# A tokeniser, attention and mixture-of-experts layer on one core: unread TensorE products at the start of each second pass and in the lead-in, transposes of the second maxima one step sooner, first values ahead of the next batch's first embedding slots

## The diff under test

TensorE gets products that nobody reads: `idle(count)` multiplies the identity with a 128x192 weight into the PSUM bank `psO`, which is free then. One is put between the two score steps of n = 1, two behind the transposes of `h` at n = 0, four and seven around the transposes of `h` in the lead-in. The second maxima's transposes go from n = 1 to n = 0. In batch 0 the four first embedding slots of batch 1 come behind the two `values` and not ahead of them. Products, operands and order of everything else stay.

```diff
 H_AT = 0
+FILLED_SCORES = (1, 1)
+FILLS_H = 2
 QK_STEPS = {2: 0, 3: 1, 5: 2}
-LATE_ROWS_AT = 1
+LATE_ROWS_AT = 0
...
+            def idle(count):
+                for _ in range(count):
+                    nc.tensor.matmul(psO[:, 0:D], ident, wp[:, 0, :], start=True, stop=True)
...
                         else:
                             tail[x](i - 1, i)
+                    if g == 0 and is_first(i):
+                        for slot in range(B_SLOTS):
+                            embed(bt, slot)
...
                     for s in range(2):
+                        if (n, s) == FILLED_SCORES and bt is not None:
+                            idle(1)
                         j = 2 * (n // TILES) + s
                         p = pair_free(i, b_unit(i, n, s))
...
                     if n == H_AT and bt is not None:
                         pe.wait_ge(h_in, bt + 1)
                         transposes(h, hraw, hT_full)
+                        if not is_first(i):
+                            pe.wait_ge(osb_in, i * QUADS)
+                        idle(FILLS_H)
...
             pe.wait_ge(preset, PRESETS)
+            idle(4)
             pe.wait_ge(h_in, 1)
             transposes(h, hraw, hT_full)
+            idle(7)
             for g in range(QUADS):
                 products(0, g)
-            for slot in range(B_SLOTS):
-                embed(1, slot)
             attention(0, 1, 2)
```

More of the change, by code:

```diff
@@ L1474, in group @@
                         last.then_inc(full, 1)
-                def idle(count):
-                    for _ in range(count):
-                        nc.tensor.matmul(psO[:, 0:D], ident, wp[:, 0, :], start=True, stop=True)
                 def turn(*half):
```

## The computation

```python
# x: (8, 3, 512, 192); everything is float32
def tok(xyz, freq_bands, W):                      # Fourier features, then one large product
    xb = 2.0 * jnp.pi * xyz[..., None] * freq_bands            # 6 bands
    feat = jnp.concatenate([jnp.sin(xb), jnp.cos(xb)], axis=-1).reshape(b, n, -1)   # 6912 features
    return jnp.einsum('bnf,of->bno', feat, W)                  # (8, 512, 192)

def attn(x):                                      # 12 heads of 16
    q, k, v = split(x @ w_qkv.T + b_qkv)
    a = softmax(einsum('bhnd,bhmd->bhnm', q, k) * 16 ** -0.5)
    return einsum('bhnm,bhmd->bhnd', a, v).reshape(b, n, c) @ w_proj.T + b_proj

def ffn(x):                                       # 8 experts, the two best of each token, capacity 1280
    ...                                           # rms norm, silu(g) * u, weighted sum of the two

h = tok(x); h = layernorm(h + attn(h)); out = layernorm(h + ffn(h))
```

## The kernel as it stood

| | |
|---|---|
| time, median of 3 runs | 1430.66 us (1428.27 to 1432.7) |
| the profiled execution's own time | 1430.32 us |
| its span | 1428.5 us |
| TensorE matmuls busy | 1327.4 us (93%) |
| VectorE busy | 917.8 us (64%) |
| ScalarE busy | 803.8 us (56%) |
| mean granted TensorE clock | 0.964 |

### Profiler output for the unedited kernel

The page is one execution under the profiler, slowest core; times in us unless marked ns, Lnnn a source line. Parts: engine busy times, 40 slices in busy tenths (PEclk is TensorE's granted clock), DMA queues, the critical chain, the costliest instruction groups (busy, mean ns, idle before and its releaser), DMA issues.

```text
span 1428.5 us, 24404 instructions
## 1 busy us (share of the span) xinstructions
PE 1327.4 (93%) x8638; PEld 1104.7 (77%) x8638; DVE 917.8 (64%) x1615; ACT 803.8 (56%) x1207; POOL 289.9 (20%) x326
## 2 busy tenths in 40 slices
PE   7989999999999999999999999998988999999990
PEld 7979848875885788488668847874568999999990
DVE  7336645863784587458548745856874677677764
ACT  6635475556547644664574475536354666666653
POOL 0000000130022004001300310033054344344344
PEclk9989989999999999999999999999898999999996
DMA  7722002011101201120121112003015555455336
GB/s 264 220 38 44 23 18 53 13 46 47 46 6 58 51 22 45 38 54 0 45 57 35 40 29 50 4 24 76 10 73 195 111 113 101 93 109 117 58 49 187
DMA packets 84818, 95.11 MB, mean 67 GB/s; under 512 B 24061, under 2 KB 67765, under 8 KB 83722
## 3 DMA queue, kind: packets, MB, share of 16 engines
q1 hardware_dynamic: 66378, 76.20, 19.0%
q0 software_dynamic: 15584, 15.81, 6.9%
q10 hardware_dynamic: 2784, 2.18, 0.5%
HBM read 46.21 MB, written 28.85 MB: 53 GB/s over the span
## 4 chain that ended last, share of the span: by engine, by line
PE 75%; DVE 11%; ACT 6%; issue 4%; DMA 1%; ACTq 1%; POOL 0%; DVEq 0%; POOLq 0%; SPq 0%
PE tokacc L1221 33%; PE psG L1905 13%; PE side L1337 4%; PE psY L1915 4%; ACT pr L1096 4%; PE pair L1309 3%; PE pair L1350 3%; PE tokacc L1282 3%; DVE mx L713 3%; PE psY L1919 2%; PE psT L1890 2%; PE pair L1243 2%; PE pair L1297 2%; DVE early L532 2%; DVE den L579 1%
## 5 line engine op out<-in xcount | busy, mean ns | idle before, releaser
L1221 PE MATMUL tokacc<-wk,early 128*128 128x192 f32 x3456 | 598.4, 331 | 11.9 <-ACT early L1031 10.4
L1221 PEld LDWEIGHTS tokacc<-wk,early 128*128 128x128 f32 x3456 | 561.7, 191 | 48.6 <-issue 34.5
L713 DVE TENSOR_REDUCE mx<-pair 128x2 f32<-128x1024 f32 x168 | 198.1, 1218 | 69.1 <-PE pair L1309 65.8
L1020 ACT ACTIVATE early<-early,fb 128x1024 int32<-128x1024 f32 x96 | 109.8, 1144 | 164.6 <-PE tokacc L1221 164.6
L1096 ACT ACTIVATE pr<-pair 128x1024 f32<-128x1024 f32 x168 | 161.4, 1045 | 67.8 <-PE pair L1350 67.7
L532 DVE SCALAR_TENSOR_TENSOR early<-early,fb 128x1024 f32<-128x1024 f32 x96 | 122.7, 1278 | 115.4 <-ACT early L1020 114.7
L1905 PE MATMUL psG<-zz,w13h 128*128 128x256 f32 x960 | 168.7, 283 | 0.0
L2163 POOL DMA_INDIRECT token_sums<-ysb,zin x80 | 130.3, 1629 | 180.9 <-DVE ysb L2073 134.9
L1031 ACT ACTIVATE early<-early 128x1024 f32<-128x1024 f32 x112 | 113.6, 1014 | 60.8 <-DVE early L549 60.7
L1905 PEld LDWEIGHTS psG<-zz,w13h 128*128 128x128 f32 x960 | 136.2, 189 | 0.0
L1905 PE MATMUL psG<-zz,w13l 128*128 128x256 f32 x640 | 128.0, 281 | 0.0
(11 more groups left out here) (259 smaller groups left out, 1677.3 us busy)
## 6 DMA issues: line engine op xcount, KB each, us to landing
early<-in_x SPq DMA_DIRECT2D x16, 512.0 KB, 3.7
slot_rows<-pr SPq DMA_DIRECT2D x4, 1940.0 KB, 21.4
zin<-slot_rows SPq DMA_DIRECT2D x40, 194.0 KB, 2.4
early<-in_w SPq DMA_DIRECT2D x4, 1536.0 KB, 7.0
w13r<-in_w SPq DMA_DIRECT2D x4, 1536.0 KB, 7.1
wk<-in_wtok SPq DMA_DIRECT2D x9, 576.0 KB, 9.7
qx<-high SPq DMA_DIRECT2D x156, 32.0 KB, 2.0
kx<-high SPq DMA_DIRECT2D x156, 32.0 KB, 2.0
```

What stands on the lines that cost most here:

```text
L713: nc.vector.tensor_reduce(mx[x][:, t, k:k + n + 1:n], p[:, :, :], AX.X, ALU.max, negate=True).then_inc(left[place(i, unit(i, ("a", u)))[0] ...
L1020: nc.scalar.activation(feat[:, a, :].bitcast(I32), xt[:, c:c + 2, :].rearrange("p c n -> p (c n)"), ACT.Copy, scale=fb[:, f:f + 1]).then_i ...
L1221: last = nc.tensor.matmul(tokacc[:, t, 0:D], feat[:, slot % RING_F, m * SEQ + t * P:m * SEQ + (t + 1) * P], wk[:, kt, :], start=(slot == 0 ...
```

## Measured

Change in run time: -1.2%.

The changed kernel takes 1414.95 us (1412.05 to 1416.29, 4 runs) where the kernel before takes 1431.68 us (1428.27 to 1434.38, 4 runs): a ratio of 0.9882, 95% interval 0.9855 to 0.9909. The profiled execution took 1415.01 us, with a span of 1413.2 us and a mean granted clock of 0.975 (0.964 before).

What follows compares the result with a forecast made beforehand. TensorE (93% busy) was taken to set the end, its clock to cost time at the start of second passes. Gains of 15.5 + 3.5 + 3 - 1 = 21 us gave 1410 us, range 1404 to 1419 us.

Steps and rivals of the forecast that it cites:

- the clock in the second passes: Start of the second passes: if the fill holds the clock, five passes each give back about 3.1 us, 15.5 us together.
- the path of the moved transposes: Second passes: the transposes leave the path at n = 1, 0.5 us in each of seven passes, 3.5 us together.
- the lead-in: Lead-in: fills cover waits, products take about 4.5 not 6.8 us, first values fill the 1.50 us wait; 3 us counted.
- unread products that overrun the waits: Where the fill is longer than the waits: its overhang may take back 1 us in all.
- The price of a fall: Second pass, first scores of n = 1 to third weighing: 11.5 us at half clock, 8.4 at full, about 3.1 us.
- The rival way to a slower kernel: Second passes: clock falls anyway, unread products and transposes overrun waits by about 1 us a pass, 1438 us; slower 0.03.

## Review

### Why the prediction was right in the second passes and wrong ahead of and behind them

The prediction said 1410 us within 1404 to 1419 us; 1414.95 us was measured, inside the range. Of the 21 us that it forecast 16.7 us came. Its sum had four terms: the clock in the second passes (15.5 us), the path of the moved transposes (3.5 us), the lead-in (3 us), and 1 us taken off for unread products that overrun the waits. The first two held: for batches 0 to 5 they make 18.5 us, and 18.9 us were measured. The lead-in did not, and the last batch, which was not in the sum, took 3.9 us back in the trace.

**Main cause.** TensorE's granted clock no longer falls to 0.50 (1.2 GHz) at the start of the second passes. Before, TensorE waited there 1.25 us for the first exponentials and 0.41 us for the next (0.29 us in batch 0), and in the trace the clock was down in five passes of seven; in the changed kernel it is at 1.00 in all seven. Against a pass with a fall the changed kernel gains 3.4 to 4.6 us, against the one where the clock had stayed up 0.4 us. The six batches together gain 18.9 us between the first and the last of their transposes of `h`, more than the whole 15.3 us between the two spans.

**The clock's 15.5 us were put down to the whole fill; either part of it is nearly enough.** The prediction filled the wait with two unread products and the moved transposes together, one more unread product between the next scores, and did not ask what each does alone. The runs did (falls and waits are of one trace each; a ratio is against executions of the kernel before taken alongside, so it is not the quotient of the times in the table):

| what was changed | wait for the first exponentials, then the next | falls in seven second passes | time and ratio to the kernel before |
|---|---|---|---|
| nothing | 1.25 and 0.41 us | 5 | 1431.68 us |
| only the transposes moved into the wait | 0.82 and 0.41 us | 1 | 1418.55 us, 0.9896 (0.9867 to 0.9925) |
| transposes and new lead-in, no unread products in the passes | 0.82 and 0.42 us | 1 | 1413.47 us, 0.9870 (0.9852 to 0.9887) |
| only the unread products in the passes | 0.60 us and none | 0 | 1420.74 us, 0.9925 (0.9907 to 0.9944) |
| the whole change | 0.17 us and none | 0 | 1414.95 us, 0.9882 (0.9855 to 0.9909) |

So the gains of the two parts do not add up. Without the unread products in the passes the kernel was not measurably slower than with them (1413.47 and 1414.95 us); what they add in the traces is the last fall of seven, about 3 us, which these times do not show. How the transposes do it stays open: they are work of TensorE in the middle of the wait, they shorten what is left of it from 1.25 to 0.82 us, and in moving they also take 0.6 us from between the scores and the weighing behind it. The Trainium skill, "TensorE: Matmul & The Clock Gate", Part 4, PE-mode transpose, says of the transpose mode that it "doesn't count as PE-busy the same way"; the traces show neither whether these transposes run in that mode nor whether they count, only that with them in the wait five falls became one.

The step from a wait to a fall of the clock is not a certainty. With the same waits of 1.25 and 0.41 us the clock fell in five passes and held in two, and with 0.82 and 0.42 us it fell in one of seven, once in batch 0 and once in batch 6.

**The price of a fall** was put at 3.1 us, from the same stretch of work in a pass with and without one (11.5 and 8.4 us). From batch to batch it measured 129.66 - 126.58 = 3.1 us, within 0.1 us for three of the falls; the one in batch 5 cost 129.27 - 126.22 = 3.1 us (126.22 us is batch 5 with the unread products alone), and the one in batch 0 130.89 - 126.58 = 4.3 us. Right, but for batch 0.

**The transposes' own time** was put at 0.5 us a pass. With the unread products alone a batch takes 126.6 us, with the transposes moved as well 126.17 us: 0.4 us. Right, a little too high.

**The cost of the unread products** was put at 1 us in all. It is nothing: the unread products alone leave a batch at 126.6 us, that of an undisturbed batch before (126.58 us). Two further unread products cost 0.33 us a batch, half their own length.

**The lead-in was the step that failed.** The prediction counted 3 us there: products at full clock, the first values in the wait for the low parts of the operands (`low`), less 1 us because the transfers of q and k would then come last. It did not ask what that wait does to the clock. TensorE came to the first scores 1.8 us sooner, after waiting 2.89 us for the transfers; then the clock went down, and the second scores followed 7.67 us behind the first and not 6.06 us. From the transposes of `h` in the lead-in to those in batch 0 it took 97.52 us against 98.28 us: 0.8 us gained, and in a second trace of the changed kernel 99.51 us, which is 1.2 us lost. The four traces with the new lead-in lie between 97.5 and 99.5 us, the three with the old one between 97.9 and 98.3 us: in this stretch the new lead-in as a whole gave nothing. The times do not settle it: with the transposes moved and no unread products in the passes the kernel took 1413.47 us with the new lead-in and 1418.55 us with the old one, but in the traces of these two the one with the old lead-in is 2.8 us ahead at batch 6 and falls behind only after that. With the old order of slots and values, and the unread products of the lead-in kept, the wait was 1.08 us, the clock held, the second scores followed after 6.06 us, and the stretch took 95.86 us. The unread products of the lead-in are thus worth 2.0 to 2.4 us, in one trace against three; putting the values first takes it back. It removes a wait of 1.50 us for the low parts at 94 us, but TensorE then waits 2.9 us or more ahead of the transfers and not 1.08 us.

**The last batch was not in the sum.** Between the transposes of `h` in batch 6 and the last products of the attention the changed kernel took 117.7 us and the kernel before 113.8 us: 3.9 us lost, with the clock at 0.50 from about 999 us to 1016 us and from 1023 us to 1030 us, where it had been down from 1018 us to 1028 us and from 1041 us to 1045 us (in both traces also for the last 3 us). A second trace of the same changed kernel took 114.9 us. So 2.8 us of the loss in the first trace are within what two executions of one kernel differ by. The traces of the other kernels lie between 112.2 and 118.4 us, apart from the one with a fall in batch 6 (122.0 us). As the kernel before has one trace, it stays open whether the last batch is on average a little longer now. The Trainium skill, "TensorE: Matmul & The Clock Gate", Part 1, The HAM clock gate, says that the number of matmuls that run at the lower clock at a kernel's start varies from run to run of one kernel. In the last batch the time at 0.50 varies too, by these two traces (117.7 and 114.9 us).

In the last batch itself the clock falls in all eight traces, for the first time 60 to 63 us behind the transposes of `h` in batch 6, and there is next to no wait ahead of it, with unread products in the gaps in the kernel before as well. The first of these falls in the changed kernel comes at 998.8 us; the 6 us up to 998 us, in the view by stretches (first busy time: TensorE):

```profile
992.00:994.00 2.00, 1.92 (x10) 0.91 (x9) 2.00 (x3) 0.00 (x0) 0.00 (x0) 1.00 0.01 3
994.00:996.00 2.00, 2.00 (x14) 1.31 (x14) 2.00 (x3) 0.00 (x0) 0.00 (x0) 1.00 0.01 3
996.00:998.00 2.00, 1.71 (x11) 0.81 (x9) 2.00 (x4) 1.66 (x2) 0.00 (x0) 1.00 0.00 0
```

TensorE is busy for 5.6 of these 6 us, and the longest wait that its timeline shows from 985 us to the fall is 0.19 us. So a wait is not the only thing behind which the clock falls, and unread products do not hold it everywhere; what brings it down here stays open.

The rival way to a slower kernel, a clock that falls in spite of the fill (unread products and moved transposes), which then overruns the waits at half clock, did not come about: no second pass with unread products has a fall in any trace.

### What to carry to other kernels

Where TensorE's clock is seen to fall behind a short wait, look first for real work that can be moved into the wait: here four transposes moved by one step brought a ratio of 0.9896 (0.9867 to 0.9925) by themselves, and unread products in the passes on top of them no gain that the times could show. Size unread products by the wait's length in a row of the trace, as those beyond it cost. When work is brought forward, ask where the engine waits next and how long: here waits of 1.50 us and 1.08 us, with the clock at 1.00 behind both, became one of 2.89 us with the clock at 0.50 behind it.

### What the runs showed of the hardware

- Granted clock after a wait: after a wait for transfers of 2.86 to 3.71 us it fell to 0.50 in all four traces with the new lead-in; after 1.25 and 0.41 us it fell in five passes of seven; after 0.82 and 0.42 us in one of seven, in each of two traces; in the second passes after one wait of 0.60 us or 0.17 us in none; after a wait for transfers of 0.72, 1.05 or 1.08 us not either.
- Granted clock without a wait: in the last batch it fell to 0.50 in all eight traces, in the changed kernel behind 14 us without a wait over 0.19 us.
- Two executions of the same kernel differ by 2.8 us in one stretch of about 115 us (117.7 and 114.9 us), with the clock at 0.50 for about 27 us and about 20 us of it.
